# Graph network in four layers: where squares and scaling are done, and how the banks and evictions of the GCN projections are arranged

### Which function is being tuned?

```python
edge_index = jnp.stack([src, dst])
x = _layernorm(x + _L0_gnn_ref(x, edge_index, edge_weight, ...))
x = _layernorm(x + _L1_gnn_ref(x, edge_index, ...))   # two SAGE convolutions
x = _layernorm(x + _L2_gnn_ref(x, edge_index, ...))   # two GCN convolutions
x = _layernorm(x + _L3_gnn_ref(x, edge_index, edge_attr_8, ...))

# L1, one convolution
agg = jax.ops.segment_sum(h[src], dst, num_segments=n_nodes)
mean = agg / jnp.maximum(deg, 1.0)[:, None]
return h @ W_self + mean @ W_neigh + b

# L2, one convolution
h = x @ W
out = jax.ops.segment_sum(h[src] * norm[:, None], dst, num_segments=num_nodes)
return out + b
```

### What does the change do?

The initial rows of agg2 are multiplied by the node's degree on VectorE in `MeanProducts`, where they are made, and no longer by ScalarE when it refills a bank. The squares that agg2 and agg4 sum up are taken from the emptied copy in SBUF, after the refill and the issue of the transfers, with a semaphore `squared` of their own. In `GcnProducts` the turned rows have one bank, the projected rows two; VectorE copies the turned rows first, then floors the hidden rows, and evicts the projected rows one step later (lag 7 in place of 6).

```diff
 # aggregate
-            square_sink = sb("square_sink", [P, Q, C])
+            square_sink = sb("square_sink", [P, 2, Q, C])
...
-                    if first_scale is not None:
-                        for q in range(Q):
-                            last = a.activation(bank[:, u * Q + q, :], first[:, u, q, :], ACT.Copy, scale=first_scale[:, ds(g * Q + q, 1)])
-                        last.then_inc(sm["ready"], 1)
-                    elif before is not None:
+                    if before is not None:
                         a.activation(to, first[:, u, :, :], ACT.Copy).then_inc(sm["ready"], 1)
...
+                        if squares is not None:
+                            act.wait_ge(sm["squared"], g - (BANKS - 1))
...
-                    if squares is not None:
-                        for q in range(Q):
-                            last = a.activation(square_sink[:, q, :], bank[:, u * Q + q, :], ACT.Square, accum_out=squares[:, ds(g * Q + q, 1)])
                     last.then_inc(sm["emptied"], 1)
...
                         load_first(g + 2 * BANKS, u)
+                    if squares is not None:
+                        if not isinstance(g, int) or g >= 2:
+                            act.wait_ge(sm["squared"], g - 1)
+                        for q in range(Q):
+                            last = a.activation(square_sink[:, u % 2, q, :], kept[:, u, q, :], ACT.Square, accum_out=squares[:, ds(g * Q + q, 1)])
+                        last.then_inc(sm["squared"], 1)
 # MeanProducts, vector
+        def scale(i, u):
+            g = i * DEEP + u
+            dve.wait_ge(sm["added"], g + 1)
+            v.tensor_tensor(self.start_o[:, u, :, :], self.start_o[:, u, :, :], k.degree[:, ds(g * Q, Q)].unsqueeze(2).to_broadcast([P, Q, C]), ALU.mult)\
+             .then_inc(sm["scaled"], 1)
...
-            for lag, what in ((2, copy), (4, keep)):
+            for lag, what in ((2, copy), (4, keep), (4, scale)):
 # RowNormalise, vector
-                dve.wait_ge(self.emptied, b * DEEP + width // Q)
+                dve.wait_ge(self.squared, b * DEEP + width // Q)
 # GcnProducts
-    LAST = 6
+    LAST = 7
...
-        self.pT, self.pH, self.pN = [pb(f"pT{j}") for j in range(2)], pb("pH"), pb("pN")
+        self.pT, self.pH, self.pN = pb("pT"), pb("pH"), [pb(f"pN{j}") for j in range(2)]
...
-            for lag, step in ((0, load), (3, load_own), (9, store)):
+            for lag, step in ((0, load), (4, load_own), (10, store)):
... turn
-            if after(i, u, 2):
-                pe.wait_ge(sm["copied"], g - 1)
+            if after(i, u, 1):
+                pe.wait_ge(sm["copied"], g)
... near
-            if after(i, u, 1):
-                pe.wait_ge(sm["kept"], g)
+            if after(i, u, 2):
+                pe.wait_ge(sm["kept"], g - 1)
...
-            for lag, what in ((6, keep), (4, floor), (2, copy), (6, add)):
+            for lag, what in ((2, copy), (4, floor), (7, keep), (7, add)):
```

More of the change, by code:

```diff
@@ L281, in tensor, with aggregate @@
         pe.wait_ge(self.sm["built"], 1)
-def aggregate(nc, k, name, table, rows_of_edges, out, before=None, scale=None, tally=None, weights=None, floor=False, beside=None, first_scale=None, squares=None):
+def aggregate(nc, k, name, table, rows_of_edges, out, before=None, scale=None, tally=None, weights=None, floor=False, beside=None, squares=None):
     BLOCKS, REST = ET // RING, ET % RING
@@ L297, in aggregate @@
     sm = phase(nc, name, [f"gathered{j}" for j in range(loads)] + [f"written{u}" for u in range(BANKS)] + [f"before{u}" for u in range(BANKS)]
-               + [f"weight{u}" for u in range(RING // Q)] + ["rows", "pass_pool", "pass_dve", "arrived", "hot", "tallied", "tally_c", "tally_to_pe", "tally_offset", "onehot", "summed", "zeros", "cleared", "ready", "emptied", "weighted"])
+               + [f"weight{u}" for u in range(RING // Q)] + ["rows", "pass_pool", "pass_dve", "arrived", "hot", "tallied", "tally_c", "tally_to_pe", "tally_offset", "onehot", "summed", "zeros", "cleared", "ready", "emptied", "weighted", "squared"])
     with ExitStack() as ctx:
@@ L321, in aggregate @@
         if beside is not None:
-            beside.allocate(nc, ctx, out, [sm[f"written{u}"] for u in range(BANKS)], sm["emptied"])
+            beside.allocate(nc, ctx, out, [sm[f"written{u}"] for u in range(BANKS)], sm["squared"])
         if squares is not None:
-            square_sink = sb("square_sink", [P, Q, C])
+            square_sink = sb("square_sink", [P, 2, Q, C])
         def quads(eng, body, node_step, lag, close=None):
@@ L660, in __init__, with allocate @@
         self.sm = phase(nc, "l1p", ["w", "centred0", "centred1"] + [f"{s}{u}" for s in ("rows", "own", "near_out", "start_out") for u in range(DEEP)]
-                        + ["turned", "copied", "near", "self", "kept", "added"])
-    def allocate(self, nc, ctx, sums, summed_up, emptied):
+                        + ["turned", "copied", "near", "self", "kept", "added", "scaled"])
+    def allocate(self, nc, ctx, sums, summed_up, squared):
         def sb(nm, shape, dt=F32):
@@ L699, in store @@
             sp.dma_start(rows_of(self.near2, g), self.near_o[:, u, :, :]).then_inc(sm[f"near_out{u}"], 16)
-            sp.wait_ge(sm["added"], g + 1)
+            sp.wait_ge(sm["scaled"], g + 1)
             sp.dma_start(rows_of(self.start2, g), self.start_o[:, u, :, :]).then_inc(sm[f"start_out{u}"], 16)
@@ L795, in __init__, with allocate @@
                         + ["bias", "centred", "root", "out", "plain"])
-    def allocate(self, nc, ctx, sums, summed_up, emptied):
+    def allocate(self, nc, ctx, sums, summed_up, squared):
         def sb(nm, shape, dt=F32):
             return ctx.enter_context(nc.sbuf_tensor(f"{self.name}_{nm}", shape, dt))
-        self.sums, self.summed_up, self.emptied = sums, summed_up, emptied
+        self.sums, self.summed_up, self.squared = sums, summed_up, squared
         self.z, self.o = sb("z", [P, DEEP, Q, C]), sb("o", [P, DEEP, Q, C])
@@ L953, in body @@
         def body(i, u):
-            for lag, step in ((0, load), (3, load_own), (9, store)):
+            for lag, step in ((0, load), (4, load_own), (10, store)):
                 if live(*before_by(i, u, lag)):
                     step(*before_by(i, u, lag))
-        rounds(sp, body, 9, 3)
+        rounds(sp, body, 10, 3)
         for u in range(DEEP):
@@ L970, in turn @@
             pe.wait_ge(sm[f"rows{u}"], i * 16 + 16)
-            if after(i, u, 2):
-                pe.wait_ge(sm["copied"], g - 1)
+            if after(i, u, 1):
+                pe.wait_ge(sm["copied"], g)
             for q in range(Q):
-                last = t.transpose(self.pT[u % 2][:, q, :], self.s[:, u, q, :], k.ident[:, :])
+                last = t.transpose(self.pT[:, q, :], self.s[:, u, q, :], k.ident[:, :])
             last.then_inc(sm["turned"], 1)
@@ L986, in near @@
             pe.wait_ge(sm["floored"], g + 1)
-            if after(i, u, 1):
-                pe.wait_ge(sm["kept"], g)
+            if after(i, u, 2):
+                pe.wait_ge(sm["kept"], g - 1)
             for q in range(Q):
-                last = t.matmul(self.pN[:, q, :], self.hT[:, u, q, :], self.w[1][:, :], start=True, stop=True)
+                last = t.matmul(self.pN[u % 2][:, q, :], self.hT[:, u, q, :], self.w[1][:, :], start=True, stop=True)
             last.then_inc(sm["near"], 1)
@@ L1009, in copy @@
                 dve.wait_ge(sm["hidden"], g - (DEEP - 1))
-            v.tensor_copy(self.sT[:, u, :, :], self.pT[u % 2][:, :, :]).then_inc(sm["copied"], 1)
+            v.tensor_copy(self.sT[:, u, :, :], self.pT[:, :, :]).then_inc(sm["copied"], 1)
         def floor(i, u):
@@ L1023, in keep @@
                 dve.wait_ge(sm[f"near_out{u}"], i * 16)
-            v.tensor_tensor(self.near_o[:, u, :, :], self.pN[:, :, :], k.inv_root[:, ds(g * Q, Q)].unsqueeze(2).to_broadcast([P, Q, C]), ALU.mult)\
+            v.tensor_tensor(self.near_o[:, u, :, :], self.pN[u % 2][:, :, :], k.inv_root[:, ds(g * Q, Q)].unsqueeze(2).to_broadcast([P, Q, C]), ALU.mult)\
              .then_inc(sm["kept"], 1)
@@ L2286, in program @@
         normalise = RowNormalise(nc, k, "l1n", y2, k.inv_deg2, k.y_scale, plain, k.inv_deg, ins["L2_gnn_b2"])
-        aggregate(nc, k, "agg2", near2, k.src_row, sums, before=start2, first_scale=k.degree, beside=normalise, squares=k.squares)
+        aggregate(nc, k, "agg2", near2, k.src_row, sums, before=start2, beside=normalise, squares=k.squares)
         aggregate(nc, k, "agg3", y2, k.src_row, sums, before=y2, scale=k.inv_root, beside=GcnProducts(nc, k, ins, plain, near3, start3))
```

### Where does the old version spend its time?

How to read it: one execution, slowest core, us unless ns; L and a number is a source line. 1 busy time by engine, 2 the same in 40 slices (tenths; PEclk the granted TensorE clock), 3 DMA queues, 4 the chain that set the end, 5 groups by cost and what they waited for, 6 DMA issues and landing times. The chain is left out here.

```text
span 6838.1 us, 128579 instructions
## 1 busy us (share of the span) xinstructions
PE 4546.7 (66%) x24989; PEld 3610.3 (53%) x24990; DVE 4298.1 (63%) x13250; ACT 2399.9 (35%) x6867; POOL 4184.7 (61%) x4446
## 2 busy tenths in 40 slices
PE   5776776669779966536776765566666666346567
PEld 3555555558668755435555554344444444235445
DVE  6877775347446524863677788666666666665358
ACT  2655565337541056305210542111111111022149
POOL 7777771015675656657554677677777777357730
PEclk9888887999889976558999887577777777677679
DMA  2222224769779856977898578422222222134358
GB/s 55 79 73 73 74 75 146 224 204 384 263 240 354 296 183 200 319 245 210 271 303 264 185 229 237 141 70 70 70 69 70 70 70 70 43 96 113 84 190 288
DMA packets 631225, 1145.01 MB, mean 167 GB/s; under 512 B 126508, under 2 KB 135236, under 8 KB 630724
## 3 DMA queue, kind: packets, MB, share of 16 engines
q1 hardware_dynamic: 328484, 599.11, 26.2%
q0 software_dynamic: 133280, 236.29, 13.6%
q10 hardware_dynamic: 169344, 308.36, 13.2%
HBM read 650.35 MB, written 492.93 MB: 167 GB/s over the span
## 5 line engine op out<-in xcount | busy, mean ns | idle before, releaser
L522 PE MATMUL agg_bank<-agg_msgs,agg_onehot 128*128 x7840 | 1376.3, 333 | 761.3 <-DVE agg_onehot L467 628.8
L522 PEld LDWEIGHTS agg_bank<-agg_msgs,agg_onehot 128*128 128x128 f32 x7840 | 1206.5, 236 | 968.0 <-issue 966.2
L385 POOL DMA_INDIRECT agg_msgs<-near,agg_rows x1176 | 1211.0, 1030 | 559.2 <-issue 312.9
L467 DVE TENSOR_TENSOR agg_onehot<-iota,rel 128x512 f32<-128x512 f32 x1176 | 810.1, 689 | 852.4 <-PE agg_bank L522 407.0
L566 ACT ACTIVATE agg_kept<-agg_bank 128x512 f32<-128x512 f32 x392 | 234.1, 597 | 1347.6 <-PE agg_bank L522 1271.4
L385 POOL DMA_INDIRECT agg_msgs<-y,agg_rows x392 | 402.7, 1027 | 233.2 <-PE agg_bank L522 128.1
L382 POOL DMA_INDIRECT agg_weight<-weights,agg_rows x392 | 410.2, 1047 | 117.3 <-issue 102.8
L1509 POOL DMA_INDIRECT mlp_xs<-in_x,mlp_rows x392 | 406.8, 1038 | 116.7 <-issue 115.8
L1830 POOL DMA_INDIRECT by_source<-score_line,score_places x392 | 390.7, 997 | 127.1 <-issue 118.6
L522 PE MATMUL agg_bank<-agg_weighted,agg_onehot 128*128 x1568 | 319.5, 375 | 221.6 <-DVE agg_onehot L467 200.9
L1509 POOL DMA_INDIRECT mlp_xd<-in_x,mlp_rows x392 | 391.4, 999 | 116.1 <-issue 112.2
(11 more groups left out here) (358 smaller groups left out, 11769.1 us busy)
## 6 DMA issues: line engine op xcount, KB each, us to landing
sums<-agg_kept ACTq DMA_DIRECT2D x490, 256.0 KB, 2.3
agg_first<-start ACTq DMA_DIRECT2D x294, 256.0 KB
messages<-mlp_m SPq DMA_DIRECT2D x98, 256.0 KB, 2.1
agg_first<-in_x ACTq DMA_DIRECT2D x98, 256.0 KB, 3.0
agg_msgs<-messages SPq DMA_DIRECT2D x98, 256.0 KB
l_z<-sums SPq DMA_DIRECT2D x98, 256.0 KB, 4.7
x<-l_o POOLq DMA_DIRECT2D x98, 256.0 KB, 5.1
near<-l_near_o SPq DMA_DIRECT2D x98, 256.0 KB
```

Source lines behind the costliest of these rows:

```text
L385: pool.indirect_dma_start(msgs[:, j, :], None, table[:, :], bass.IndirectOffsetOnAxis(ap=rows[:, third, j:j + 1], axis=0)).then_inc(sm[f"g ...
L467: nc.vector.tensor_tensor(onehot[:, j, :, :], k.iota[:, 0:P].unsqueeze(1).to_broadcast([P, Q, P]), k.rel[:, ds(i * (4 * Q) + j * Q, Q)].un ...
L522: t.matmul(bank[:, column[q], :], onehot[:, j, q, :], messages[:, slot[q], :], start=False, stop=True, skip_group_check=True)\
```

### What were the times without the change?

| | us |
|---|---|
| median of 3 runs | 6812.83 (6809.7 to 6831.06) |
| profiled execution, its own time | 6839.71 |
| profiled execution, its span | 6838.1 |
| agg1, quads alone, then with MeanProducts | about 245, 420 |
| agg2, quads alone, then with RowNormalise | about 275, 370 |
| agg3, quads alone, then with GcnProducts | about 225, 460 |
| agg4, quads alone, then with RowNormalise | about 255, 350 |

### What was expected?

In the third aggregation neither engine was taken as full: TensorE and VectorE wait for each other in turn. The terms 73 + 10 - 28 - 3 + 5 gave +57 us, forecast as 6868 us, range 6815 to 6925 us.

### Faster or slower?

New time over old: 1.0108, so slower.

The changed kernel takes 6890.19 us (median; 6879.15 to 6898.09) against 6811.34 us for the kernel before, timed with it. The ratio is 1.0108, with a 95% interval from 1.0084 to 1.0132: slower by 57 to 90 us.

The account below looks back on a forecast made before the run.

Parts of the forecast that it names:

- this chain, copy, turn, hidden product and floor in one step: Third aggregation beside GCN projections: one bank makes turn wait for copy, hidden product for turn, and VectorE's floor for that product.
- The stall: Third aggregation: VectorE stands still through turn and hidden product, some 1.85 us a step against 1.1 us before.
- the growth of a whole step, 0.75 us: Third aggregation: each step grows by about 0.75 us from VectorE's longer wait, +73 us over 98 groups.
- 83 us in all with the clock: Third aggregation: +73 us for the longer steps and +10 us for clock lost by an idler TensorE.
- The clock: Third aggregation: an idler TensorE may lose some clock, +10 us.
- The second aggregation: First half of the second aggregation: about 0.7 us of VectorE's refill wait comes back for some 40 groups, -28 us.
- the squares still fill ScalarE: Second aggregation: squares keep ScalarE full, so only about 0.7 us a group comes back, -28 us.
- The fourth aggregation: Fourth aggregation: gains perhaps 3 us.
- The scaling added to the first aggregation: First aggregation: one more VectorE operation of 0.7 us a group where TensorE is 90% busy, +5 us.
- a way to a faster kernel: Second and third aggregations: all 90.9 us of refill wait return, stall costs +50 us, about 6775 us; faster had chance 0.11.

### Why was the prediction right, and where its sizes were off?

**The main cause.** In the GCN projections beside the third aggregation, the one bank of turned rows can be overwritten only after VectorE has copied the tile before, and VectorE did that one step after TensorE wanted the bank. TensorE's turn then started only after the copy, the hidden product ran behind the turn, and VectorE's next operation, the floor, reads that hidden product. So the two engines took turns within every step: the floor waited 196.8 us for the hidden product, and this stretch grew from 451.3 to 581.9 us. Before, VectorE's eviction of the projected rows had waited 98.3 us in the same stretch. With that part of the change put back the kernel took 6758.61 us, 0.991 of the kernel before. With the copy one step earlier and all else kept, the floor's wait was 6.8 us, the stretch 418.8 us and the kernel 6734.5 us, 0.988 of the kernel before: once the one bank is freed in time, the new arrangement is 32 us shorter than the old one. The prediction named this chain, copy, turn, hidden product and floor in one step, and both runs bear it out.

The Trainium skill, "PSUM — Partial Sum Buffer", section "Summary: rules for kernel authors", advises to read PSUM from a different bank than the one that the running matmul targets, and to guard a bank by semaphores. In this kernel a semaphore guards the one bank of turned rows, and no run lets a matmul and a copy meet in it. The turn waited 190.0 us on that semaphore (121.7 us with two banks), and with the earlier copy no more than 17.0 us, so that a single bank costs little when it is freed in time.

**The stall: right at full clock.** The prediction gave 1.85 us in which VectorE stands still between the copy and the floor. Where the hidden product took 1.02 us, the trace shows an idle time of 1.6 to 1.8 us; over all steps the mean is 2.07 us. From start to start of the two operations the median is 2.40 us.

**The step that failed: the growth of a whole step, 0.75 us, and 83 us in all with the clock.** The stretch grew by 130.6 us, which is 1.35 us a step. In its middle, where every operation of the projections takes part, a step grew by 1.55 us. Mean distances there between the starts of VectorE's operations, in us:

| from, to | before | after |
|---|---|---|
| copy to floor (before: copy to addition) | 0.597 | 2.779 |
| floor to eviction of projected rows (before: floor to copy) | 0.659 | 0.667 |
| eviction to addition (before: eviction to floor) | 0.609 | 0.875 |
| addition to one-hot | 1.048 | 1.108 |
| one-hot to copy (before: one-hot to eviction, with its wait) | 1.718 | 0.753 |
| sum | 4.631 | 6.182 |

Three terms were mis-sized or missing. The clock: 10 us were allowed, but in 37 of 90 steps the hidden product took 1.5 to 1.9 us and the floor came over 2.6 us after the copy, 37 us in all above 2.40 us. The addition: the 0.75 us left the 0.6 us behind an eviction as they were, but with nothing between the two the addition waits for the eviction's result, 0.875 us on average, about 27 us over 98 groups. The copy: 0.753 us behind the one-hot and not 0.6, about 15 us. The sizes taken over 98 groups are upper bounds, since the first steps are shorter: the first five took 16.8 us together, against 22.4 us before. With the addition moved one step on, its distance fell to 0.598 us, the stretch to 522.6 us, and the kernel took 1.0025 of the kernel before.

**The clock follows from the stall.** TensorE's granted clock in the stretch fell from 0.98 to 0.88 once it waited some 2.0 us in each step for the copy and not 1.3, and in most of those 37 steps the hidden product took 1.91 us and not 1.02, the lower of its two levels, 1.2 in place of 2.4 GHz. With the near product computed twice in that waiting time TensorE waited 1.4 us a step, the clock was 0.95, the steps with a late floor cost 9 us and not 37, and the stretch was 25.8 us shorter in spite of the added work. The Trainium skill, "TensorE: Matmul & The Clock Gate", section "HAM oscillation — how this bites in real kernels", describes a loop whose waits drop the clock again in each pass and advises to restructure the loop so that TensorE stays busy. The traces agree in that TensorE fell to the lower clock again and again with a wait in nearly every step; here it is a wait for another engine's copy, none over 3.0 us, and not for a transfer.

**The second aggregation: right in sign, half in size.** The prediction gave back 28 us, since "the squares still fill ScalarE". That step failed. ScalarE was busy only 183 of 276 us there; what counted was how long VectorE waited for ScalarE to refill a bank with initial rows, 90.9 us before and 25.3 us after. With the squares alone moved behind the refill the stretch fell by 29 us, with the scaling of the initial rows alone moved to VectorE by 35 us (one run each), with both by 57 to 58 us.

**Smaller terms.** The fourth aggregation gained 9 us and not 3; with the GCN projections put back the trace shows 14 us (254.1 against 268.0), and with the squares alone moved 16 us (251.7). The scaling added to the first aggregation cost nothing that can be seen, 394.9 against 399.0 us, where 5 us had been allowed: VectorE's wait for TensorE before the addition ahead of it fell from 40.8 to 14.2 us.

**The sum.** The loss in the third aggregation was 1.6 times as large as forecast (130.6 us and not 83), the gain in the second 2.1 times (57.9 and not 28). That these two misses partly cancelled is luck, and it kept the total near: +57 us was forecast, +79 us measured, +60 us by the stretches of the trace. (Added to the 6812.83 us of the kernel before, the forecast's terms give 6870 us and not the 6868 us stated.) The prediction also named a way to a faster kernel, in which all 90.9 us of the refill wait come back and the stall costs only 50 us. Of that wait 65.6 us came back, and 57.9 us of time, about midway between the 28 us of the sum and the 90.9 us; the stall cost far more than 50 us.

### What carries over to other kernels?

When a double buffer is cut to one, look up in which step of each in-order stream it is freed, and not only whether it is freed. If the engine that frees it goes on in the same step to something that stands behind the next use, both engines run in turn, and one step of lag undoes it: here 4.3 us a step with the copy one step earlier, and not 6.0. Cost the wait at either clock, since the stall itself can slow TensorE, and keep an unrelated operation between two that depend on each other. For a refill, count the delay until it is ready, and not the busy share of the engine that does it.

### What did the runs show of the hardware that was not expected?

More work made TensorE's part faster: with the near product computed twice, 2948 instead of 2120 matmuls in about the same window, the granted clock was 0.95 and not 0.88, and the stretch 25.8 us shorter; the whole kernel took 1.0074 and not 1.0108 of the kernel before. At the clock of 0.88 TensorE waited for the copy in nearly every step, 2.0 us on average and at most 3.0 us.

VectorE's addition started 0.598 us after the start of an eviction that it does not read, and 0.875 us on average after the start of one that it does.
